# A decoder layer: projections placed between head 0's maxima, early context keys, and cross attention's V products in two halves

## What was changed

The projections of q and k are ordered by half of the heads, twelve of the sixteen run ahead of the maxima, and the other four, the V products, the context keys and the context V are issued between the maxima of the prologue (`beside_maxima`). They use single banks outside the maxima's ring; the remainder of the context keys is taken by GpSimd. The input and the RoPE tables are loaded in four chunks on two queues, the parts are stored by ScalarE's queue, and head 0's loads are shared between SyncE's and ScalarE's queues as soon as eight items are stored. The slope table is made 128 wide and spread by its store, and constants without a reader are removed. In cross attention the keys of three heads are loaded before the queries are stored, and head 0's queries wait for the first half of them only. A `beat` string orders cross attention's block as two scores, fill, score, fill, half of the V products, fill, score, fill, the other half, fill; `lay_out` gives each fill and score a row group that alternates along it.

```diff
...
+        self.beat = beat
+        if beat:
+            self.lay_out()
...
+    def lay_out(self):
+
...
+        group, left, self.orders = {}, [self.nm // 2, self.nm // 2], []
+        for b in range(self.nb):
+            slot = (b + LEAD) % self.nb
+            fills = list(range(self.first(slot), self.first(slot + 1)))
+            blocks, order, last = [[0, 1], [2, 3]], [], None
+            for op in self.beat:
+                if op == "P":
+                    last = None
+                    continue
+                if op == "f" and not fills:
+                    continue
+                room = left if op == "f" else [len(q) for q in blocks]
+                g = 1 - last if last is not None else int(room[1] > room[0])
+                if not room[g]:
+                    g = 1 - g
+                if op == "f":
+                    group[fills.pop(0)] = g
+                    left[g] -= 1
+                else:
+                    order.append(blocks[g].pop(0))
+                last = g
+            assert not fills
+            self.orders.append(tuple(order))
+        self.table, count = [], [0, 0]
+        for n in range(self.nm):
+            g = group[n]
+            self.table.append((count[g] // self.split + TT // 2 * g, count[g] % self.split))
+            count[g] += 1
...
 SELF = Plan(TT, QB, True, 2, 2)
-CROSS = Plan(NXP // P, XCH, False, 4, 4)
+CROSS = Plan(NXP // P, XCH, False, 4, 4, "SSfSfPfSfPf")
...
-        PREP1 = items_of("q", QB) + items_of("k", QB) + items_of("xk", NXP // 4)
+        PREP1 = [(kind, half, c * QB, QB) for half in range(CT) for c in range(4) for kind in "qk"]
+        KEYS = items_of("xk", NXP // 4)
         PREP2 = items_of("xq", QB)
+        FIRST = len(PREP1) - 4
         dest = {"q": qD, "k": kD, "xk": kxD, "xq": qxD}
-        NPREP = len(PREP1)
...
+
+        def stored(engine, count):
+            for i in range(3):
+                engine.wait_ge(s_st[i], 16 * ((count - i + 2) // 3))
+
+        def load_head(engine, A, plan, qsrc, ksrc, h, c, groups=(0, 1), which="qk"):
+            QF32, KF32 = QO.bitcast(F32), KO.bitcast(F32)
+            head = bass.ds(h * D, D)
+            ld = A.loaded[c]
+            for g in groups:
+                q = QF32[64 * g + BIAS_ROWS:64 * g + M_ROWS, c, :]
+                k = KF32[64 * g + BIAS_ROWS:64 * g + M_ROWS, c, 0:plan.nk * P]
+                cols = slice(g * HALF, (g + 1) * HALF)
+                if "q" in which:
+                    engine.dma_start(q[0:2 * D, :], qsrc[0:2, head, cols]).then_inc(ld, 16)
+                    engine.dma_start(q[2 * D:3 * D, :], qsrc[0, head, cols]).then_inc(ld, 16)
+                if "k" not in which:
+                    continue
+                engine.dma_start(k[0:2 * D, :], ksrc[0:1, head, :].to_broadcast([2, D, plan.nk * P])).then_inc(ld, 16)
+                engine.dma_start(k[2 * D:3 * D, :], ksrc[1, head, :]).then_inc(ld, 16)
+                if A is SA:
+                    engine.dma_start(KF32[64 * g + 1:64 * g + BIAS_ROWS:2, c, :],
+                                     slD[bass.ds(h * 6, 6), :][0:4:2, :]).then_inc(ld, 16)
+
+        def first_head_ready(engine):
+            stored(engine, 8)
+            engine.wait_ge(s_slout, 16)
+            engine.wait_ge(s_const, 16 * 2 * RING)
 
         def head_steps(engine, body):
...
-            sp.dma_start(XT[:, :, :], xT.rearrange("(k p) n -> p k n", p=P)).then_inc(s_x, 16)
             sp.dma_start(wqkv[:, :, :], wqkvT.rearrange("(k p) n -> p k n", p=P)).then_inc(s_w, 16)
-            sp.dma_start(wrot[:, :, :], wrotT.rearrange("(k p) n -> p k n", p=P)).then_inc(s_w, 16)
-            sp.dma_start(cosS, cosT).then_inc(s_rope, 16)
-            sp.dma_start(sinS, sinT).then_inc(s_rope, 16)
+            for c in range(4):
+                cols = slice(c * QB, (c + 1) * QB)
+                sp.dma_start(XT[:, :, cols], xT.rearrange("(k p) n -> p k n", p=P)[:, :, cols]).then_inc(s_x[c], 16)
...
             sp.dma_start(negD, negS).then_inc(s_neg, 16)
-            store_parts(PREP1[0:16], 0)
-            sp.wait_ge(s_q, 16)
...
-                for h in range(RING):
-                    load(h, h)
...
+                    for h in range(RING):
+                        load_head(sp, A, plan, qsrc, ksrc, h, h, (0, 1), "k")
+                    stored(sp, NPREP + len(PREP2) // 2)
+                    load_head(sp, A, plan, qsrc, ksrc, 0, 0, (0, 1), "q")
+                    stored(sp, NPREP + len(PREP2))
+                    for h in range(1, RING):
+                        load_head(sp, A, plan, qsrc, ksrc, h, h, (0, 1), "q")
                 place_shift(0, 0)
...
+                    for h in range(RING):
                         stage(h, h)
-                        for piece in range(8):
-                            table(h, h, piece)
+                    for j in range(len(KEYS)):
+                        i, w = len(PREP1) + j, KEYS[j][3]
+                        pool.wait_ge(s_kc, j + 1)
+                        pool.wait_ge(s_kh, j + 1)
+                        pool.tensor_tensor(parts[:, i % 3, 1, 0:w], QF[:, i % 3, 0:w], parts[:, i % 3, 0, 0:w].bitcast(F32),
+                                           ALU.subtract).then_inc(s_kl, 1)
+                    for piece in range(8):
+                        table(1, 1, piece)
                     pool.wait_ge(s_m, 16 * 5)
                     pool.tensor_tensor(X[:, :, :], X[:, :, :], bpS[:, :].unsqueeze(1).to_broadcast([P, TT, C]), ALU.add).then_inc(s_xb, 1)
+                    stored(pool, NPREP)
+                    for piece in range(8):
+                        table(2, 2, piece)
                     pool.wait_ge(A.table, 8 * RING)
                     pool.wait_ge(s_xb, 1)
+                    pool.wait_ge(s_vs, TT + NXP // P)
...
-                        for k in range(CT):
...
+            def beside_maxima(n):
+
+                if n < 4:
+                    prep_item(PREP1[FIRST + n], FIRST + n)
+                    return
+                n -= 4
+                bank = single_bank(n)
+                if n < TT:
+                    if n < 4:
+                        pe.wait_ge(s_prepfree, len(PREP1) - 1 + n // 2)
+                    else:
+                        pe.wait_ge(s_vs, n - 3)
+                    v_proj(XT, wqkv, 2 * C, n, bank)
+                elif n < TT + len(KEYS):
+                    j = n - TT
+                    if j == 0:
+                        pe.wait_ge(s_c, 16 * 6)
+                        pe.wait_ge(s_zero, 3)
+                    if j < 4:
+                        pe.wait_ge(s_vs, n - 3)
+                    else:
+                        pe.wait_ge(s_kh, j - 3)
+                    kind, half, c0, w = KEYS[j]
                     for k in range(CT):
-                        mm = pe.matmul(B[4 + i % 2][:, 0:C], src[:, k, t * P:(t + 1) * P], wt[:, k, off:off + C],
+                        mm = pe.matmul(bank[:, 0:w], xwk[:, k, half * P:(half + 1) * P], CX[:, k, c0:c0 + w],
                                        start=(k == 0), stop=(k == CT - 1))
-                    mm.then_inc(s_v, 1)
-
-            pe.wait_ge(s_x, 16)
+                    mm.then_inc(s_xk, 1)
+                elif n < TT + len(KEYS) + NXP // P:
+                    t = n - TT - len(KEYS)
+                    if t < 4:
+                        pe.wait_ge(s_kh, len(KEYS) - 3 + t)
+                    else:
+                        pe.wait_ge(s_vs, TT + t - 3)
+                    v_proj(CX, xwv, 0, t, bank)
+
             pe.wait_ge(s_w, 32)
-            prep(PREP1[0:16], 0)
-            v_proj(XT, wqkv, 2 * C, TT, 0)
-            pe.wait_ge(s_c, 16 * 6)
...
-            prep(PREP1[16:], 16)
-            v_proj(CX, xwv, 0, NXP // P, TT)
+            for i in range(FIRST):
+                prep_item(PREP1[i], i)
 
...
+                def pv_batch(b, h, c, part=0, of=1):
+
+                    if part == 0:
+                        pe.wait_ge(A.exps, plan.nu * h + (4 * b + 4))
+                        if b == 0 and not (isinstance(h, int) and h == 0):
+                            pe.wait_ge(A.saved, h)
+                    cols = slice(part * QB // of, (part + 1) * QB // of)
                     for n in range(4):
                         qb = plan.order(b)[n]
-                        mm = pe.matmul(OA[32 * qb:32 * qb + 32, :], VS[:, c, b, :], PT[(c * plan.nu + 4 * b + n) % PRING],
-                                       start=(b == 0), stop=(b + 1 == nk), skip_group_check=True)
-                    mm.then_inc(A.pv, 1)
+                        mm = pe.matmul(OA[32 * qb:32 * qb + 32, cols], VS[:, c, b, :], PT[(c * plan.nu + 4 * b + n) % PRING][:, cols],
+                                       start=(b == 0 and part == 0), stop=(b + 1 == nk), skip_group_check=True)
+                    if part == of - 1:
+                        mm.then_inc(A.pv, 1)
...
+                        if plan.beat:
+                            n, part, of = 0, 0, plan.beat.count("P")
```

(51 more changed lines are left out.)

## The computation

```python
x = layernorm(x + self_attn(x))            # x: 2048 x 256, 16 heads of 16, RoPE on q and k
x = layernorm(x + cross_attn(x, context))  # context: 1601 x 256, padding mask
x = layernorm(x + moe(x))                  # 8 experts of 1024, top 2, gelu
# self_attn: softmax(q k^T * scale + min(j - i, 0) * slope * 8) v, no causal mask, then proj and bias
# cross_attn: softmax(mask(q k^T) / sqrt(16)) v, then Wo
```

## Baseline

| what | value |
|---|---|
| median of 3 runs | 2141.86 us (2141.07 to 2147.95) |
| profiled execution | 2133.19 us, span 2131.4 us |
| PE, DVE, ACT, POOL busy | 88%, 66%, 54%, 17% of the span |
| maxima, self, plain (L1252) | x128, 1219 ns each on DVE |
| maxima, cross (L1250) | x1024, 568 ns each on DVE |
| exponentials (L1095) | 128x512, 601 ns each on ACT |
| stretch 120 to 160 us | PE busy 4.76 us, DVE 4.22 us, granted clock 0.50 |
| stretch 1000 to 1040 us | PE busy 14.94 us, DVE 15.39 us, granted clock 0.54 |
| stretch 1100 to 1600 us (cross heads) | PE busy 471.40 us, DVE 449.99 us, ACT 368.68 us, granted clock 1.00 |

### One profiled run, no edit

One profiled execution on the slowest core, in us unless ns is written; L12 is line 12 of the kernel. 1 busy time (PEld: TensorE's weight loads), 2 busy tenths in 40 slices (PEclk: granted clock), 3 DMA queues, 4 the chain that ended last, 5 costly groups with the idle time before them and its releaser, 6 DMA issues.

```text
span 2131.4 us, 28733 instructions
## 1 busy us (share of the span) xinstructions
PE 1883.6 (88%) x10052; PEld 971.4 (46%) x10052; DVE 1406.8 (66%) x2859; ACT 1152.7 (54%) x2244; POOL 361.4 (17%) x566
## 2 busy tenths in 40 slices
PE   6908899999999999986799999999999859999994
PEld 2504333333333333333444333333432447888883
DVE  6507899999999999515788989898893261000003
ACT  1200477777777777752067777777776512222221
POOL 6104022222222222010000000000000002333331
PEclk9956799999999999978579999999997958999997
DMA  6420001000010000002100010100000034666664
GB/s 234 160 101 16 2 25 36 33 28 26 25 37 34 26 26 25 2 1 90 48 11 30 22 39 21 37 24 32 29 21 1 11 119 125 196 190 174 180 188 113
DMA packets 76809, 135.39 MB, mean 64 GB/s; under 512 B 11204, under 2 KB 55389, under 8 KB 74445
## 3 DMA queue, kind: packets, MB, share of 16 engines
q1 hardware_dynamic: 67610, 121.36, 16.9%
q0 software_dynamic: 9056, 12.21, 3.1%
HBM read 103.77 MB, written 29.11 MB: 62 GB/s over the span
## 4 chain that ended last, share of the span: by engine, by line
PE 71%; DVE 13%; ACT 6%; issue 4%; DMA 3%; SPq 2%; POOL 0%; POOLq 0%; DVEq 0%; ACTq 0%
PE banks L856 20%; PE banks L846 17%; PE banks L808 11%; PE banks L1030 8%; PE banks L1042 7%; ACT XT L1095 4%; DVE wset L1256 3%; DVE skip L1256 2%; PE banks L760 2%; ACT late L1095 2%; DVE CM L1252 2%; DVE CM L1250 1%; PE banks L923 1%; PE banks L764 1%; PE banks L819 1%
## 5 line engine op out<-in xcount | busy, mean ns | idle before, releaser
L1095 ACT ACTIVATE XT<-banks 128x512 f32<-128x512 f32 x1240 | 665.8, 601 | 346.2 <-PE banks L846 256.5
L808 PE MATMUL banks<-oper 52*128 52x512 f32 (+1 forms) x2048 | 719.9, 445 | 49.1 <-DMA oper<-kxD 26.2
L846 PE MATMUL banks<-oper 54*128 54x512 f32 x1856 | 696.5, 461 | 48.5 <-ACT XT L1095 20.1
L1250 DVE TENSOR_REDUCE CM<-banks 128x1 f32<-128x402 f32 x1024 | 515.0, 568 | 78.6 <-PE banks L808 71.4
L808 PEld LDWEIGHTS banks<-oper 52*128 52x128 f32 x2048 | 357.0, 196 | 315.7 <-DVE CM L1250 175.0
L846 PEld LDWEIGHTS banks<-oper 54*128 54x128 f32 x1856 | 308.9, 189 | 404.9 <-ACT XT L1095 239.6
L1095 ACT ACTIVATE late<-banks 128x512 f32<-128x512 f32 x616 | 334.3, 601 | 108.1 <-PE banks L846 93.6
L856 PE MATMUL banks<-XT,VS 128*32 128x512 f32 x2480 | 342.2, 625 | 2.0 <-ACT XT L1095 1.4
L1460 DVE TENSOR_SCALAR YS<-banks,gs 128x256 f32<-128x256 f32 x46 | 22.3, 484 | 310.7 <-PE banks L1042 256.4
L1162 ACT ACTIVATE HID<-banks,b1E 128x256 f32<-128x256 f32 x184 | 77.0, 470 | 224.9 <-PE banks L1030 224.9
L856 PE MATMUL banks<-late,VS 128*32 128x512 f32 x1232 | 168.4, 619 | 0.3
(11 more groups left out here) (190 smaller groups left out, 1473.6 us busy)
## 6 DMA issues: line engine op xcount, KB each, us to landing
W<-in_w1T_dram SPq DMA_DIRECT2D x23, 1024.0 KB
W<-in_w2T_dram SPq DMA_DIRECT2D x23, 1024.0 KB, 5.5
oper<-kD SPq DMA_DIRECT2D x32, 256.0 KB
oper<-kxD SPq DMA_DIRECT2D x32, 208.0 KB
qD<-parts SPq DMA_DIRECT2D x8, 512.0 KB, 2.7
kD<-parts SPq DMA_DIRECT2D x8, 512.0 KB, 2.7
oper<-qD SPq DMA_DIRECT2D x32, 128.0 KB
oper<-kD SPq DMA_DIRECT2D x32, 128.0 KB
```

What stands on the lines that cost most here:

```text
L808: mm = pe.matmul(slot[:, n * QB:n * QB + ch], QO[64 * g:64 * g + M_ROWS, c2, col:col + P], KO[64 * g:64 * g + M_ROWS, c2, k0:k0 + ch], sta ...
L846: pe.matmul(bank, KO[64 * g:64 * g + S_ROWS, c, b * P:(b + 1) * P], QO[64 * g:64 * g + S_ROWS, c, q0:q0 + QB], start=True, stop=True).then ...
L1095: act.activation(PT[(c * plan.nu + u) % PRING], S[(c * plan.nu + u) % SBANKS], ACT.Exp).then_inc(A.exps, 1)
L1250: dve.tensor_reduce(CM[:, a, b:b + 1], slot[:, 0:ch], AX.X, ALU.max).then_inc(A.freed, 1)
```

## Expected

The prediction took a serial prologue, a key-load wait at cross attention's start and ScalarE's wait behind undivided V batches as limits, with VectorE pacing blocks afterwards. Savings of 80 + 18 + 30 = 128 us gave about 2015 us, range 1975 to 2055.

## On the chip

The median of three runs is 2037.29 us (2035.54 to 2068.56), against 2141.86 us before: a ratio of 0.95, 95% interval 0.9459 to 0.9541. The profiled execution has a span of 2035.5 us against 2131.4 us, 95.9 us less.

The account below looks back on a forecast made before the run.

Parts of the forecast that it names:

- The first stretch: Before self attention's head 0: interleaved work puts head 0 at 145 to 165 us, worth 70 to 90 us.
- the work in between: Prologue: remaining work issued between 42 maxima, each position taking 1.35 to 1.6 us against VectorE's 1.22 us per maximum.
- a start at 72 us: Prologue: stores and head 0's loads bring the first maximum to about 72 us, an estimate.
- the four slower positions: Prologue: four interleaved projections on VectorE add about 12 us to the 42 maxima.
- that store leave the path: Prologue: the context-key store, a 19.34 us wait, leaves the path, as do the separate value products.
- Cross attention's start: Before cross attention's head 0: the 16.12 us key-load wait goes and half the queries suffice, about 18 us off.
- Cross attention's blocks: Inside cross attention: at most 0.24 us per block over 208 blocks (50 us), of which 30 us was taken.
- two halves let VectorE set the pace: Cross attention's block: split V products bring the fourth score about half a microsecond sooner, so VectorE (2.55 us) bounds it.
- The cost of splitting: Cross attention's V batch: the second start of a batch was assumed to stay near 0.2 us.
- strongest way to a slower kernel: Cross attention's blocks: halves cost TensorE 0.8 us more each, 166 us in all, giving about 2210 us; chance of slower 0.04.

## Afterwards

### Why the prediction held in sum, and not in its parts

The forecast was 2015 us, from 1975 to 2055; 2037.29 us were measured. The direction and the range held; the forecast saving of 128 us was 104.6 us in the medians and 95.9 us in the traces.

**Main cause.** The kernel became faster because three serial stretches became shorter, as the two traces show: head 0's first score moved from 229.0 to 193.8 us (35.2 us), the start of cross attention fell by 16.0 us, and cross attention's heads by 43.0 us, of which 26.7 us in the heads with maxima and 16.3 us in the last head. Self attention's heads moved by 1.8 us, and all that follows cross attention's heads by 0.1 us. With cross attention's old block put back alone, a block at full clock took 2.862 us instead of 2.710 us; with the old late loads of cross attention's keys put back alone, its start took 119.7 us instead of 103.1 us. No run put the old prologue back; the first stretch is read from the two traces, and its parts were not priced one by one. The last head's 16.3 us are luck as far as the runs show (see below): without them the changed kernel would have taken about 2054 us, an estimate from the median, just inside the range.

**The first stretch: the step that failed.** The prediction said that each of the 42 maxima with the work in between would take 1.35 to 1.6 us, little above VectorE's 1.22 us, and so took 70 to 90 us off; 35.2 us went. From its own terms, the four slower positions included, the maxima would end some 74 us after a start at 72 us, at 146 us (141 to 151; it stated 145 to 165 us). They started at 80.2 us, since the last of head 0's loads, issued at 62.04 us, took 18.00 us to land. TensorE set the pace: a maximum's product of 0.66 us and a V product of 1.06 us make 1.72 us at full clock. The term that failed is thus the work in between, priced at 0.13 to 0.38 us of a position, where TensorE's share was 1.06 us. The eight context keys took about 2.3 us each. From 147.4 us on, the remaining fourteen positions took 46 us instead of 21 us, in which TensorE first stood waiting (5.5 us for ScalarE, which waited 18.2 us for the context keys' stores; the prediction had that store leave the path) and was then granted half its clock, where the same pair takes 1.15 + 2.00 = 3.15 us. The excess is therefore about 8 us before the start, 14 us up to 147.4 us and 26 us in the tail.

**What stops TensorE there.** The first theory was that the context keys' stores cause the tail. They are not enough to explain it. The stores did wait behind the loads of two heads (7.7 us to landing, median); with those loads put off they landed in 2.5 us. But head 0's first score then came at 200.4 us, behind a 10.3 us wait for VectorE and one of 8.6 us for head 1's loads, and with only head 2's loads put off at 192.6 us, behind a 10.30 us wait for VectorE, whose small subtraction ran beside a long GpSimd addition. In all three the granted clock was 0.50 from 160 to 195 us, although TensorE was busy for 35 of 38 us in the changed kernel's trace. What a prologue without any stop would take stays open; at 1.72 us per pair the thirteen last V products would need 22.4 us from 147.4 us on and head 0 would start at about 170 us, an estimate from the trace, still past the forecast.

**Cross attention's start.** The prediction took 18 us off this stretch, because the keys are loaded before the queries exist and head 0 waits for half of the queries; 16.0 us went, from 119.1 to 103.1 us, and came back with the old late loads. This step held.

**Cross attention's blocks.** The prediction took 30 us, from 0.24 us per block at most, and held that two halves let VectorE set the pace. At full clock a block fell by 0.147 us, from 2.857 to 2.710 us, and the heads with maxima gave 26.7 us: the size held. The end state is not shown to be the one forecast. VectorE was busy for 289.76 of 300 us after (269.97 before), but TensorE for all 300.00 us (282.74 before), and with the halves in the old order a block was 0.044 us shorter still with the same reductions per block. So VectorE alone does not set the changed block's pace. The prediction also counted 208 blocks, of which the 13 of the last head have no maxima. The cost of splitting, 2 x 0.64 - 1.06 = 0.22 us per batch, was the 0.2 us assumed. The step also missed that the gain was not the halves' alone: in the new order with V undivided a block took 2.776 us, so the order and its row groups gave 0.086 us and the halves 0.066 us. In the old order the halves gave 0.196 us, down to 2.666 us. The two changes overlap, and the order was not needed with the halves.

**The last cross head.** The prediction had no term for it. Before, it took 59.7 us at a granted clock of 0.74, after, 43.4 us at 1.00. It is not shown that the block's change did that: a kernel with the very same block, changed only in when cross attention's keys and queries are loaded, ran its last head in 70.4 us at 0.52. The first stretch gave some 45 us less than the 80 us taken for it; the last head's 16.3 us, which no term had, and the 80 us width of the range kept the time inside.

**Slower by the cost of the halves.** The prediction's strongest way to a slower kernel was that the halves cost TensorE 0.8 us more per block; 0.22 us were measured.

### What to carry to other kernels

When independent work is put between steps of a serial stretch, price each engine's share of one step: here VectorE's 1.22 us step became TensorE's 1.72 us step, and only then could the time be read. Ask next what else uses the queues, buffers and engines that the new work uses, because in each of the three prologues traced with such stops some 40 us at half clock followed. Split a batch where a loop of several engines passes through it, and try the split in the old order too.

### What the runs showed of the hardware

- The same instructions of cross attention's last head, with VectorE nearly idle, took 43.4 us at a granted clock of 1.00 in two traces and 70.4 and 71.3 us at 0.52 and 0.51 in two others, with TensorE busy for more than 95% in all. 1.00 and about 0.5 are its two levels, 2.4 and 1.2 GHz. The 27 to 28 us between them are near the 33 us between executions of the changed kernel; that those come from this head is not shown.
- VectorE's subtraction of 128x16 elements took 8.73 us beside a GpSimd addition of 8.82 us, and 0.72 us in the changed kernel, where GpSimd ran pieces of 0.76 us at that time, and 0.18 us in the kernel before, where GpSimd stood idle. The Trainium skill, page "SBUF — State Buffer", section "SBUF: two separate sides", states that VectorE, when it reads two inputs from SBUF, and GpSimd share a pair of ports that one of them holds for a whole instruction while the other blocks. The trace agrees: both operations end together, 8.82 us after GpSimd's start.
- The last of a head's ten loads took 18.00 us to land when it was issued at 62.04 us, with the ten shared between two queues, and 18.05 us when it was issued at 154.22 us, with all ten on SyncE's queue. So these two traces show no gain from the sharing; it was not varied alone.
